# First two streams of the second convolution made by columns, projection-first groups, permuted nodes: one change to a two-layer graph kernel

## The chip, the cores and the metric

The kernel runs on the 8 NeuronCores of one Trainium2 chip, in two dies (cores 0 to 3 and 4 to 7). The batch of 16 graphs is split, two to a core, and no core talks to another. The metric is the device time in microseconds (us) of the slowest core.

## What is computed

`x` is (16, 1024, 256) and `adj` (16, 1024, 1024). Layer 0 acts on the first 25 nodes alone, in five groups `g` of them; layer 1 acts on all nodes.

```python
A = adj_g + eye;  dinv = A.sum(-1) ** -0.5;  nadj = dinv[:, :, None] * A * dinv[:, None, :]
h     = relu(nadj @ (x_g @ W1[g]) + b1[g])                 # 256 -> 512
out_g = relu(nadj @ (h @ W2[g]) + b2[g])                   # 512 -> 256
fused[:, idx_g] += softmax(fusion_w)[g] * out_g            # idx_g: nodes of group g
x = layernorm(x + fused)                                   # layer 0 ends

h = relu(bn1(conv1(x^T, kernel 1)));  h = bn2(conv2(h, kernel 17, pad 8));  x_conv = relu(h + x^T)^T
s = x @ w_se.T + b_se;  A = exp(-dist(s, s)) * adj;  x_nmp = A @ relu(x @ w_msg.T + b_msg)
out = layernorm(x + GRU([x_conv, x_nmp], x))               # layer 1
```

## The kernel before

Everything is one program with an order written out by hand for each engine: SyncE (loads, stores), GpSimd (powers, some DMA sums), ScalarE, VectorE, TensorE. A float32 product is made from three float32r products of high and low halves (`products`, L83): a "split" is a cast on ScalarE (the high half) and a subtraction on VectorE (the low half).

**Groups (layer 0).** For each group `k` there are four steps on TensorE: `U` projects (L905), `H` multiplies by the normed adjacency (L915), `S` applies `W2` (L925), `O` multiplies by the adjacency again (L934). `FILLS` gives their order and their turn on the four banks `pY`. ScalarE reads `U`, `H` and `S`; VectorE adds the bias to `O` (`bias_out`, L602), ScalarE weights it (`weight_out`, L455), VectorE adds it up (`add_out`, L612). The 25 nodes lie in 64 rows (32 for each graph).

**x.** The 16 tiles of `x` (128 nodes by 256) are normed in four phases: statistics on VectorE (`norm`, L568), power on GpSimd, `scale_x` on ScalarE (L407). Only tile 0 of each graph waits for the groups (L786). Five units of tiles are then transposed (L858), split (`high_x` L415, `low_x` L594), go through conv1 (`conv1`, 12 matmuls for each unit) and `relu_h` (L425) into `h4`. The last unit, 4, is tile 0 of both graphs.

**Convolution.** conv2 is a sum of twelve tap products `conv2(n)`, n = 0 to 11, of 36 matmuls each (24 in product 9). A product needs split taps (`taps_high` L401, `taps_low` L657 or L660) and a split stream of differences of `h4` (`stream` L667 to L692, `high_d` L466, `low_d` L632). There are nine streams; products 0 and 1 use stream 0, product 2 stream 1, product 3 stream 2. Results are taken from the banks by `first_sums` (L474), `sums` (L724 and, from product 8 on, L718 straight into `y`) and `add_up` (L733). Taps are first combined from the loaded `even` and `odd` taps (`sum_pairs`, L792 for the first, `outer_taps`, `inner_taps`). In `y` a view of one residue of the node number, of four, is taken:

```python
return y[:, co, :, :].rearrange("p b (w r) -> p b w r", r=4)[:, :, :, 2 * odd + p]
```

so that neighbours in the view stand four floats (16 bytes) apart. Before the first product VectorE makes streams 0, 1 and 2 and their low halves in whole, and stream 0 needs `relu_h` of unit 4:

```python
for k in range(1, SLOTS):
    stream(k)
for k in range(1, SLOTS):
    low_d(k)
```

**Nodes.** During products 9 to 11 the distances and messages of the first graph begin (`multiply_s`, `multiply_rows`, `multiply_msg`, `low_msg` L1451). After product 11 the gathers (`A @ msg`), then gates and the last norm follow, to the end; nothing in these stages is changed but the order of nodes in `x`, `adj` and `out`.

## Time and profile before

| | |
|---|---|
| time, median of 3 runs | 378.93 us (378.44 to 381.69) |
| profiled execution, device time | 378.04 us |
| its span on the slowest core (core 2) | 376.2 us |
| busy: TensorE, VectorE, ScalarE, GpSimd | 335.5, 289.5, 155.3, 37.0 us |
| DMA | 36.52 MB, 97 GB/s over the span |

The span runs from the first to the last instruction of a core; the time of the execution has 1.8 us more around it. Busy shares are means over stages with different limits, so the reading goes by stage: groups and x to about 61 us, conv2 to about 192 us, then gathers and gates.

### The profile page before, as it was taken

Reading aid. Unit: us, or ns where it says so; the run is one execution under the profiler, and the core shown is the slowest. Engines: PE = TensorE matmul, PEld = TensorE weight load, DVE = VectorE, ACT = ScalarE, POOL = GpSimd, SP = SyncE. Lnnn points to the kernel's source line nnn. Section 1 sums busy time; section 2 is a strip of 40 time slices with the busy share of each in tenths; the row PEclk is TensorE's granted clock in tenths of the full one; section 3 lists DMA queues with packets and bytes.
Section 4 is the critical chain, followed back from the end, with each engine's and each line's share of the span. In section 5 each row is a group of like instructions: output and inputs, shape, how many; then the busy total and the mean of one; then the engine's idle time right before and its main releaser. Section 6 shows DMA issues by size and latency. Waiting matters only on the chain.

```text
span 376.2 us, 4510 instructions; the slowest of 8 cores (367.6 to 376.2 us)
## 1 busy us (share of the span) xinstructions
PE 335.5 (89%) x1565; PEld 260.8 (69%) x1565; DVE 289.5 (77%) x523; ACT 155.3 (41%) x257; POOL 37.0 (10%) x59
## 2 busy tenths in 40 slices
PE   3989966985999998999796999998999979989992
PEld 1356655864888876658664787786888858868882
DVE  1417847899887988899999776778758777886875
ACT  1357756154436233363375534635232443231211
POOL 1122000000022101400000000000000000000342
PEclk9989978898999998999899999999899999999997
DMA  7999960000157905506456412103221231100110
GB/s 201 268 300 303 287 239 2 0 0 0 30 84 118 189 2 84 84 2 184 151 158 178 139 32 83 56 2 95 77 68 53 75 84 57 30 28 28 44 44 28
DMA packets 23311, 36.52 MB, mean 97 GB/s; under 512 B 2328, under 2 KB 15128, under 8 KB 23288
## 3 DMA queue, kind: packets, MB, share of 16 engines
q1 hardware_dynamic: 19144, 30.65, 26.8%
q0 software_dynamic: 3856, 5.51, 9.2%
q8 instruction: 12, 0.20, 0.2%
q10 hardware_dynamic: 288, 0.08, 0.1%
q14 instruction: 11, 0.09, 0.1%
HBM read 26.79 MB, written 4.19 MB: 82 GB/s over the span
## 4 chain that ended last, share of the span: by engine, by line
PE 40%; DVE 34%; issue 11%; ACT 9%; DMA 4%; SPq 1%; POOL 1%; DVEq 0%; POOLq 0%; ACTq 0%
PE f_pY L83 23%; PE f_pT L83 6%; DVE Dlo L632 4%; DMA w<-in_l_w 4%; PE f_pH L83 3%; PE f_pY L925 3%; DVE Alo L1469 3%; ACT whi L401 2%; DVE y L718 2%; DVE y L733 2%; ACT Dhi L466 2%; DVE wlo L660 2%; ACT E L1326 2%; DVE rz L1491 1%; PE f_pY L934 1%
## 5 line engine op out<-in xcount | busy, mean ns | idle before, releaser
L83 PE MATMUL f_pY<-Dhi,whi 128*128 128x512 f32 x140 | 58.2, 415 | 10.8 <-DVE wlo L657 5.3
L83 PE MATMUL f_pY<-Dlo,whi 128*128 128x512 f32 x140 | 57.1, 408 | 0.0
L83 PE MATMUL f_pY<-Dhi,wlo 128*128 128x512 f32 x140 | 56.8, 406 | 0.0
L83 PEld LDWEIGHTS f_pY<-Dhi,whi 128*128 128x128 f32 x140 | 27.6, 197 | 19.1 <-DVE wlo L657 6.5
L466 ACT CAST Dhi<-Dt 128x1036 fp32r<-128x1036 f32 x18 | 18.2, 1056 | 50.8 <-DVE Dt L689 21.8
L1463 DVE TENSOR_TENSOR E<-E,adj 128x512 f32<-128x512 f32 x32 | 22.0, 688 | 21.2 <-ACT E L1326 21.2
L83 PEld LDWEIGHTS f_pY<-Dhi,wlo 128*128 128x128 f32 x140 | 27.6, 197 | 6.9
L83 PEld LDWEIGHTS f_pY<-Dlo,whi 128*128 128x128 f32 x140 | 27.7, 198 | 6.4
L1362 ACT ACTIVATE th<-rz 128x512 f32<-128x512 f32 x16 | 10.1, 633 | 52.1 <-DVE rz L1491 52.1
L83 PE MATMUL f_pY<-Ahi,msgh 128*128 128x512 f32 x64 | 26.4, 413 | 5.5 <-DVE Alo L1469 5.3
L632 DVE TENSOR_TENSOR Dlo<-Dt,Dhi 128x1036 fp32r<-128x1036 f32 x18 | 21.4, 1233 | 6.7 <-ACT Dhi L466 6.7
L83 PE MATMUL f_pY<-Ahi,msgl 128*128 128x512 f32 x64 | 25.6, 400 | 0.0
L83 PE MATMUL f_pY<-Alo,msgh 128*128 128x512 f32 x64 | 25.5, 399 | 0.0
L1260 POOL TENSOR_TENSOR n_rstd<-n_veps,half 128x1 f32<-128x1 f32 x16 | 8.7, 545 | 152.6 <-DVE n_veps L1525 152.6
L1326 ACT ACTIVATE E<-f_pH 128x512 f32<-128x512 f32 x32 | 18.6, 592 | 11.8 <-PE f_pH L1630 11.8
L1369 ACT ACTIVATE nn<-n_arg 128x256 f32<-128x256 f32 x16 | 6.7, 418 | 39.8 <-DVE n_arg L1506 39.8
L1469 DVE TENSOR_TENSOR Alo<-E,Ahi 128x512 fp32r<-128x512 f32 x32 | 21.9, 684 | 0.0
L83 PE MATMUL f_pY<-whhh,xhi 128*128 128x512 f32 (+1 forms) x56 | 20.2, 360 | 1.9 <-DVE rz L1491 1.4
L1337 ACT CAST Ahi<-E 128x512 fp32r<-128x512 f32 x32 | 19.6, 614 | 1.4 <-DVE E L1463 1.4
L83 PEld LDWEIGHTS f_pY<-Ahi,msgh 128*128 128x128 f32 x64 | 12.2, 191 | 11.3 <-DVE Alo L1469 9.4
L83 PE MATMUL f_pY<-wihh,chi 128*128 128x512 f32 (+1 forms) x52 | 18.0, 345 | 2.0 <-DVE ylo L1476 2.0
L83 PE MATMUL f_pY<-whhl,xhi 128*128 128x512 f32 (+1 forms) x56 | 19.1, 341 | 0.0
(236 smaller groups left out, 816.5 us busy)
## 6 DMA issues: line engine op xcount, KB each, us to landing
adj<-in_adjT SPq DMA_DIRECT2D x32, 256.0 KB, 2.9
w<-in_l_w SPq DMA_DIRECT2D x10, 512.0 KB, 12.1
even<-in_conv_w SPq DMA_DIRECT2D x2, 1152.0 KB, 20.5
x<-in_x SPq DMA_DIRECT2D x4, 512.0 KB, 19.3
odd<-in_conv_w SPq DMA_DIRECT2D x2, 1024.0 KB, 20.8
y<-xlo POOLq DMA_DIRECT2D x4, 512.0 KB, 7.0
n_x<-x_scratch SPq DMA_DIRECT2D x16, 128.0 KB, 2.4
out<-outt SPq DMA_DIRECT2D x16, 128.0 KB, 2.0
```

Of the source, the lines that this page charges most:

```text
L83: last = nc.tensor.matmul(out, a, b, start=start and k == 0, stop=stop and k == len(steps) - 1)
L401: nc.scalar.activation(whi[:, n % 2], src, ACT.Copy, scale=0.5 if inner else 1.0).then_inc(wh, 1)
L466: nc.scalar.copy(Dhi[:, a, ch, :, 0:DW], Dt[:, a, ch, :, 0:DW]).then_inc(dh, 1)
L632: nc.vector.tensor_tensor(Dlo[:, a, ch, :, 0:DW], Dt[:, a, ch, :, 0:DW], Dhi[:, a, ch, :, 0:DW].bitcast(F32), ALU.subtract).then_inc(dl, 1)
L660: nc.vector.tensor_tensor(wlo[:, n % 2], src, whi[:, n % 2].bitcast(F32), ALU.subtract).then_inc(wo, 1)
L925: ins = nc.tensor.matmul(bank_of("S", k)[0:GR, 0:D], hT[:, k, e, :], w2[k][:, e, :], start=e == 0, stop=e == HC - 1)
L1260: nc.gpsimd.tensor_tensor(rstd[:, :], veps[:, :], half[:, 0:1], ALU.pow).then_inc(g_p, 1)
L1326: nc.scalar.activation(E[:, n % 4], pD[n % 2][:, :], ACT.Exp).then_inc(e_r, 1)
L1337: nc.scalar.copy(Ahi[:, n % 3], E[:, n % 4]).then_inc(ah_r, 1)
L1362: nc.scalar.activation(th[:, :], rz[:, :], ACT.Tanh, scale=0.5).then_inc(th_r, 1)
L1463: nc.vector.tensor_tensor(E[:, n % 4], E[:, n % 4], adj[:, n % 4], ALU.mult).then_inc(a_r, 1)
L1469: nc.vector.tensor_tensor(Alo[:, a], E[:, n % 4], Ahi[:, a].bitcast(F32), ALU.subtract).then_inc(alo_r, 1)
```

## The change

**Nodes are permuted** inside each tile of 128: the host lays node 4w + r at place 32r + w, in `x`, `adj` and the result. A residue of four is then a run of 32 neighbours in `x1`, `xhi`, `xlo` and `y`; `relu_h` sorts it out as it writes `h4`.

```diff
                 def y_part(co, p, odd):
 
-                    return y[:, co, :, :].rearrange("p b (w r) -> p b w r", r=4)[:, :, :, 2 * odd + p]
+                    return y[:, co, :, :].rearrange("p b (k r w) -> p (b k) r w", r=4, w=WR)[:, :, 2 * odd + p, :]
+
+                def by_tile(x):
+
+                    return x.rearrange("p (q w) -> p q w", w=WR)
...
-        "x": np.ascontiguousarray(x.reshape(B, NT, P, D).transpose(0, 2, 1, 3)),
-        "adjT": np.ascontiguousarray(adj.transpose(0, 2, 1).reshape(B, NT, P, N).transpose(0, 2, 1, 3)),
+        "x": np.ascontiguousarray(x.reshape(B, NT, WR, 4, D).transpose(3, 2, 0, 1, 4).reshape(P, B, NT, D)),
+        "adjT": np.ascontiguousarray(adj.reshape(B, NT, WR, 4, NT, WR, 4).transpose(0, 6, 5, 4, 1, 3, 2).reshape(B, P, NT, N)),
```

**Streams 0 and 1 by columns.** `EDGE` is 34; columns 34 to 258 of a stream come from tiles 1 to 7, columns 0 to 33 need tile 0. Each column part is differenced, cast and subtracted by itself, and product 0 is multiplied in two parts. Stream 2 is made in whole, its `low_d` after `inner_taps`.

```diff
+        NE, EDGE = 2, (PAD + P) // 4
+        EARLY, LATE = (EDGE, DW), (0, EDGE)
...
+                def first_difference(i, edges):
+
+                    S, to = h4[:, :, 1::2, :], Dt[:, 0]
+                    if edges == EARLY:
+                        v.wait_ge(hr, DC * (NU - 2) + i + 1)
+                        ch = slice(2 * i, 2 * i + 2)
+                    else:
+                        v.wait_ge(hr, DC * NU)
+                        ch = slice(0, 2 * DC)
+                    lo, hi = slice(*edges), slice(edges[0] + 1, edges[1] + 1)
+                    nc.vector.tensor_tensor(to[:, ch, :, lo], S[:, ch, :, lo], S[:, ch, :, hi],
+                                            ALU.subtract).then_inc(de if edges == EARLY else dla, 1)
+
+                def second_sum(p, edges):
+
+                    S, to = h4[:, :, 1::2, :], Dt[:, 1]
+                    lo, hi = slice(*edges), slice(edges[0] + 1, edges[1] + 1)
+                    if edges == EARLY:
+                        v.wait_ge(hr, DC * (NU - 1))
+                        v.wait_ge(gm, HIDDEN)
+                    one, other = (S[:, :, 1, lo], S[:, :, 0, hi]) if p == 0 else (S[:, :, 0, hi], S[:, :, 1, hi])
+                    return nc.vector.tensor_tensor(to[:, :, p, lo], one, other, ALU.add)
...
+                def conv2_early(ci):
+
+                    if ci == 0:
+                        pe.wait_ge(wo, 1)
+                        pe.wait_ge(fadd, 1)
+                    pe.wait_ge(del_, ci + 1)
+                    for co in range(DC):
+                        conv2_steps(0, ci, co, slice(EDGE, H2 // 2), ci == 0, ci == DC - 1)
+
+                def conv2_late():
+
+                    pe.wait_ge(dlal, 1)
+                    for ci in range(DC):
+                        for co in range(DC):
+                            ins = conv2_steps(0, ci, co, slice(0, EDGE), ci == 0, ci == DC - 1)
+                            if ci == DC - 1:
+                                ins.then_inc(c2, 1)
+
```

**Loads.** x is loaded in five parts between the weights of the groups; the taps come in six loads of 768 KB, 6 KB in a row for each partition, with a semaphore for each third; before they came in four loads of 1,024 and 1,152 KB, in rows of 1 KB.

```diff
+                load_w1(0)
+                sp.dma_start(small[:], t["l0_small"]).then_inc(gl, 16)
+                load_w1(1)
+                load_w1(2)
+                load_w1(3)
                 load_x(0)
+                load_w1(4)
...
+                load_w2(0)
+                load_x(1)
+                load_w2(1)
+                load_w2(2)
+                load_x(2)
+                load_x(3)
+                load_w2(3)
+                load_w2(4)
+                load_x(4)
+                for i in (0, 2, 1):
+                    sp.dma_start(even[:, i], t["conv2_w"][:, 0, i]).then_inc(wl[i], 16)
+                    sp.dma_start(odd[:, i], t["conv2_w"][:, 1, i]).then_inc(wl[i], 16)
```

**Groups.** `O` is now transposed (`sup2` is the stationary side, 64 columns for each of two halves of D), its bias is a 65th row of the matmul, ScalarE reads the bank itself (`bias_out` is gone), the sum is in `fusedT`, and `fuse` transposes it back into a bank (four transposes), from which one VectorE addition adds it to tile 0. The loads `x0T`, `small` stay first. TensorE's order:

```diff
+                for k in range(3):
+                    project(k)
+                transpose_adj(0)
+                project(3)
+                hidden(0)
+                project(4)
+                hidden(1)
+                support(0)
+                hidden(2)
+                transposes(0)
+                hidden(3)
+                support(1)
+                hidden(4)
+                support(2)
+                transposes(1)
                 conv1(0)
+                support(3)
+                group_out(0)
+                support(4)
+                group_out(1)
+                group_out(2)
+                transposes(2)
+                group_out(3)
                 conv1(1)
-                transposes(2)
                 transposes(3)
+                group_out(4)
                 conv1(2)
+                fuse(0)
+                conv1(3)
                 transposes(4)
-                conv1(3)
+                conv2_early(0)
                 conv1(4)
+                conv2_early(1)
+                conv2_late()
                 multiply_s, multiply_rows, dist, multiply_msg, nodes_late = nodes_tensor(pe)
-                for n in range(NS):
+                for n in range(1, NS):
```

Every transpose goes to `pT` and every conv1 to `pH`, so unit e waits for unit e - 1 to be read. VectorE's order from the first `add_out` on (before it: the adjacency, norm 0, norm 1, w1lo, low_x(0), softmax of the weights, norm 2, norm 3, low_x(1), coefficients):

```diff
-                v.wait_ge(wl, 32 * DC)
-                v.wait_ge(gm, len(ACT_FILLS))
+                nc.vector.tensor_scalar(wsm[:, :], wexp[:, :], wrec[:, :], None, ALU.mult).then_inc(sm, 1)
+                add_out(1)
+                v.wait_ge(wl[0], 32)
                 nc.vector.tensor_tensor(taps(1, 0), taps(0, 0), taps(2, 0), ALU.add).then_inc(gs0, 1)
                 low_x(2)
-                low_x(3)
                 v.wait_ge(gs0, 1)
                 nc.vector.tensor_copy(whi[:, 0], tap_source(0)[0]).then_inc(wh, 1)
+                add_out(2)
+                low_x(3)
+                add_out(3)
+                add_out(4)
+                v.wait_ge(fm, 1)
+                v.wait_ge(x_ld[4], 16)
+                nc.vector.tensor_tensor(x1[:, :, 0, :], x1[:, :, 0, :], bank_of("F", 0)[:, :].rearrange("p (b d) -> p b d", b=B),
+                                        ALU.add).then_inc(fadd, 1)
+                v.wait_ge(fadd, 1)
+                norm(4)
+                v.wait_ge(pads, 2)
+                v.wait_ge(gm, PROJECTED)
+                first_difference(0, EARLY)
+                taps_low(0)
+                low_early(0, 0)
+                first_difference(1, EARLY)
+                second_sum(0, EARLY).then_inc(de, 1)
                 low_x(4)
-                taps_low(0)
-                v.wait_ge(pads, 3)
-                stream(0)
+                second_sum(1, EARLY).then_inc(de, 1)
+                low_early(0, 1)
                 sum_pairs(2)
+                low_early(1, 0)
+                first_difference(0, LATE)
+                low_early(1, 1)
+                low_late(0)
+                second_sum(0, LATE)
+                second_sum(1, LATE).then_inc(dla, 1)
                 v.wait_ge(gs, 1)
                 taps_low(1)
                 sum_pairs(1)
                 outer_taps(0)
+                low_late(1)
                 v.wait_ge(gs, 2)
-                for k in range(1, SLOTS):
-                    stream(k)
-                for k in range(1, SLOTS):
-                    low_d(k)
                 inner_taps(0, 0)
+                stream(2)
+                taps_low(2)
                 inner_taps(0, 1)
+                low_d(2)
                 for n in range(NS):
                     if n > 2:
```

ScalarE's order from `weight_out(0)` on (before it: four `read_sup1`, `relu_group(0)`, `read_sup1(4)`, `scale_x(0)`, `relu_group(1)` and `(2)`, `read_sup2(0)`, `w1hi`, `high_x(0)`, `scale_x(1)`, Exp, `high_x(1)`, `read_sup2(1)`, `relu_group(3)` and `(4)`, `scale_x(2)`, `read_sup2(2)` and `(3)`). Exp of the weights was the first activation before:

```diff
+                weight_out(0)
+                relu_h(0)
+                weight_out(1)
+                read_sup2(4)
+                weight_out(2)
+                scale_x(3)
+                high_x(2)
+                relu_h(1)
+                high_x(3)
                 weight_out(3)
                 weight_out(4)
-                scale_x(2)
-                relu_h(0)
-                high_x(2)
-                scale_x(3)
-                high_x(3)
-                relu_h(1)
-                high_x(4)
                 relu_h(2)
                 relu_h(3)
+                high_early(0, 0)
+                scale_x(4)
+                high_x(4)
+                high_early(0, 1)
+                for i in range(DC):
+                    high_early(1, i)
                 relu_h(4)
-                high_d(0)
+                high_late(0)
                 taps_high(1)
-                for k in range(1, SLOTS):
-                    high_d(k)
+                high_late(1)
                 for n in range(NS):
                     if n in (1, 2):
                         first_sums(n - 1)
                     if n == NS - 2:
                         hi_rows(0, 0)
+                    if n == 2:
+                        high_d(2)
                     if 1 <= n < NS - 1:
                         taps_high(n + 1)
                     if n in STREAM_AT:
```

## Rows read from the trace of the kernel before

**Rows 1.** The list of cores: span and mean granted TensorE clock.

```profile
core 2: 376.2 us, clock 0.958
core 3: 367.6 us, clock 0.975
```

**Rows 2.** The waits of TensorE, 65 to 200 us: us in total, times, longest.

```profile
PE f_pY L83 <- DVE wlo L657: 5.3, 1, 5.3
...
PE f_pT L83 <- DVE mt L1451: 2.3, 1, 2.3
PE f_pY L83 <- DVE wlo L660: 1.8, 1, 1.8
```

**Rows 3.** Busy time by stretch: length, then PE, PEld, DVE, ACT, POOL (instructions), granted clock, DMA.

```profile
57.27:90.74 33.47, 24.46 (x101) 19.98 (x101) 29.98 (x23) 16.33 (x20) 0.00 (x0) 0.91 0.00 0
90.74:182.15 91.41, 87.24 (x369) 67.54 (x368) 83.19 (x82) 36.28 (x39) 12.20 (x11) 0.97 0.46 90
...
100.00:140.80 40.80, 40.80 (x176) 32.56 (x174) 36.12 (x36) 16.23 (x15) 6.56 (x6) 1.00 0.57 97
140.80:152.80 12.00, 10.18 (x38) 8.04 (x38) 10.88 (x13) 3.41 (x3) 2.89 (x2) 0.86 0.49 71
```

**Rows 4.** VectorE in order of time, 48 to 102 us: start, length, instruction, idle before.

```profile
49.43 1.76 DVE L792 TENSOR_TENSOR pairs<-even,odd 128x1536 f32<-128x1536 f32 x1 [2.70 <-DMA odd<-in_conv_w]
...
57.27 0.85 DVE L594 TENSOR_TENSOR xlo<-f_pY,xhi 128x256 fp32r<-128x256 f32 x2 [3.35 <-ACT xhi L415]
...
89.06 1.76 DVE L657 SCALAR_TENSOR_TENSOR wlo<-pairs,whi 128x1536 fp32r<-128x1536 f32 x1 [0.49 <-ACT whi L401]
...
101.99 1.75 DVE L660 TENSOR_TENSOR wlo<-even,whi 128x1536 fp32r<-128x1536 f32 x1
```

**Rows 5.** VectorE in order of time, 124 to 212 us.

```profile
140.83 1.75 DVE L660 TENSOR_TENSOR wlo<-odd,whi 128x1536 fp32r<-128x1536 f32 x1
...
182.15 0.67 DVE L1451 TENSOR_TENSOR mt<-f_pT,bmsg 128x512 f32<-128x512 f32 x1
```

**Rows 6.** VectorE by line and form: busy, mean ns of one, idle before.

```profile
L718 DVE SCALAR_TENSOR_TENSOR y<-f_pY,scale,y 128x512 f32<-128x512 f32 x8 | 8.7, 1130 | 0.0
...
L724 DVE TENSOR_TENSOR Y<-Y,f_pY 128x512 f32<-128x512 f32 x8 | 5.0, 682 | 0.0
```

**Rows 7.** VectorE in order of time, 0 to 40 us.

```profile
16.59 1.41 DVE L568 BATCH_NORM_STATS2 stats<-x 128x6 f32<-128x256 f32 x4 [3.36 <-DMA x<-in_x]
...
29.09 1.41 DVE L568 BATCH_NORM_STATS2 stats<-x 128x6 f32<-128x256 f32 x4 [0.38 <-DMA x<-in_x]
```

**Rows 8.** The chain that ended last, 20 to 62 us: start, length, work.

```profile
20.50 3.55 PE f_pY L925 x8
24.05 1.03 PE f_pY L915 x8
25.08 1.87 PE f_pY L925 x8
...
32.84 1.02 PE f_pT L858 x8
...
41.57 2.99 PE f_pH L83 x12
...
59.70 0.73 PE f_pH L83 x6
```

**Rows 9.** ScalarE in order of time, 0 to 90 us.

```profile
1.65 1.28 ACT L489 ACT_TABLE_LOAD   x1 [1.65 <-PEq L1813]
...
43.61 3.05 ACT L407 ACTIVATE x<-x,offset,rstd 128x256 f32<-128x256 f32 x6
...
76.59 2.02 ACT L466 CAST Dhi<-Dt 128x1036 fp32r<-128x1036 f32 x2 [7.53 <-DVE Dt L689]
...
80.81 1.08 ACT L474 ACTIVATE M<-f_pY 128x512 f32<-128x512 f32 x2
```

**Rows 10.** TensorE in order of time, the first gather.

```profile
191.95 0.50 PE L83 MATMUL f_pY<-Ahi,msgh 128*128 128x512 f32 x1
```

More of the change, by code:

```diff
@@ new lines, in whole_program @@
+        tap_units = [Region(nc, f.taps.end + k * unit, unit) for k in range(4)]
+        x1 = Region(nc, f.sums.end, 4 * B * NT * D).sb("x1", [P, B, NT, D])
+        w1_places = [hi_places[0], hi_places[0], hi_places[1], hi_places[1], lo_places[0]]
+        w1 = [place.sb(f"w1_{k}", [P, DC, DH]) for k, place in enumerate(w1_places)]
+        w2_places = [p_place, p_place, pair_units, pair_units, pair_units]
+        w2 = [place.sb(f"w2_{k}", [P, HC, D])[:, :, :] for k, place in enumerate(w2_places)]
@@ L373, in _ @@
                                         half[:, 0:2 * DC], ALU.pow).then_inc(pows, 1)
-                for ph in range(1, 4):
+                for ph in range(2, NPH):
                     rstd_of(ph)
@@ L487, in _ @@
                 act.dma_start(b1[:], t["l0_b1"]).then_inc(b1l, 16)
+                act.dma_start(fw_all[:], t["l0_fw"]).then_inc(b1l, 16)
+                act.dma_start(nadjT[GR:GR + 1], t["l0_member"]).then_inc(b2l, 16)
+                act.dma_start(sup2[GR:GR + 1], t["l0_b2"]).then_inc(b2l, 16)
+                act.wait_ge(b1l, 32)
+                for k in range(4):
+                    read_sup1(k)
+                relu_group(0)
+                read_sup1(4)
+                scale_x(0)
+                relu_group(1)
@@ new lines, in group_out, with fuse, conv2_steps @@
+                    ins.then_inc(om, 1)
+                def fuse(k):
+                    pe.wait_ge(fr_g, NG - 1)
+                    bank_free("F", k)
+                    for b in range(B):
+                        for c in range(DC):
+                            ins = nc.tensor.transpose(bank_of("F", k)[:, b * D + c * P:b * D + (c + 1) * P],
+                                                      fusedT[:, c, b, :], ident[:, :])
+                    ins.then_inc(fm, 1)
+                def conv2_steps(n, ci, co, ws, start, stop):
```

374 lines of the change are left out of this document (186 added, 188 removed).

## The prediction

> **What bounds the kernel now.** The list of cores comes first: core 2 sets the time at 376.2 us, core 3 is through in 367.6 [rows 1]. I follow core 2, since its profile is the one shown. Next come the waits of TensorE in the convolution: 5.3 us for the split taps of product 2, 1.8 for those of product 8, 2.3 for the biased message `mt`, which VectorE reaches only after all its sums [rows 2]. All three name VectorE. The table of stretches says why: from 57.27 to 90.74 VectorE is busy 29.98 of 33.47 us, from there to 182.15 it is busy 83.19 of 91.41, and its gaps are short waits for ScalarE's casts. Between its waits TensorE runs without a gap, 176 matmuls in 40.8 us at a granted clock of 1.00 (2.4 GHz), a pitch of 0.233 us; behind the wait of product 8 the stretch has 0.86 [rows 3]. So in conv2 VectorE bounds and TensorE is close behind. Ahead of conv2 the order of time shows VectorE idle for 2.70 us until the taps are loaded and for 3.35 us until unit 4 is cast, and only then, at 57.27, does it start to work without pause [rows 4]. Two things can save time: VectorE's unbroken work starts earlier, or it becomes less.
>
> **Part 1: loads.** I count bytes in SyncE's order. The first x load ends a sum of 3,314 KB and was there at 16.6 us, the second load of x ends 6,810 KB and was there at 29.1 [rows 7]: 280 KB a us. `w2_0` ends 4,090 KB before and after the change, so support 0 still starts at 20.5 [rows 8]. After the change x load 1 ends 4,602 KB (22 us), x load 4 ends 7,674 (32), the first pair of taps 9,210 (38), the last 12,282 (49 to 51; before, all taps were there at 49.4 [rows 4]). VectorE asks for the first pair behind `add_out(1)`, by the walk below at about 41, and for the last at about 66. The wait of 2.70 us is gone; what covers it is 3 us of slack, and beyond that each us late costs one.
>
> **Part 2: groups.** TensorE works them in its new order without a wait of mine over 0.2 us, so its sum is the time. From 20.5: support 0 3.55 (at the lower clock, as before), four supports at 1.87, three hiddens at 1.03 [rows 8]: 14.1. `O` changes from 256 columns to twice 64; half a hidden, 0.52, is the nearest row, five are 2.6. Transposes of units 0 to 3 are 28 at 1.02 / 8, 3.6; conv1 of units 0 and 1 is 12 matmuls of 512 columns each, 2.8 by the pitch, 5.6; unit 2 has three quarters of the columns, 2.1; `fuse` is four transposes, 0.5 [rows 3, 8]. Sum 28.5, end 49.0. Queued on ScalarE are `scale_x` (3.05 for six tiles, 1.5 for three [rows 9]), `high_x`, `relu_h` and the reads; its longest run, from `high_x(1)` at 32.9 to `read_sup2(3)`, is 4.9 us and meets support 3 at 37.6. VectorE loses `bias_out`, and its `add_out` (now 128 by 128) hides behind conv1. Then the addition to tile 0 takes 0.7 and the statistics of two tiles some 1.4 (1.41 for four tiles [rows 7] and the small instructions), so VectorE's unbroken work starts at 51.2, not at 57.3. The new order ends the groups no earlier than the old one; what pays is that nothing waits after them.
>
> The first activation was Exp and the trace has a single table load, 1.28 us at the start [rows 9]; now a copy comes first and Exp tenth or later, so a second load may stand before `high_x(1)`. It would push relu 3 and support 3 by about 1 us; I take 0 in the sum and 0 to 1.5 for the range. The Trainium skill (ScalarE: Activation LUTs, What ACT_TABLE_LOAD costs) puts every switch to a different set at 2.66 us with its drain; by it the sum would be some 2 us worse, if a copy selects another set than Exp. No row before shows a switch.
>
> **Part 3: streams by columns.** The work of VectorE's stretch from 57.27 to 90.74 stays: the low half of unit 4, taps 0 to 3, streams 0 to 2, the pair sums. It is 29.98 us [rows 3]; streams 0 and 1 take thirteen instructions for eight, at most 0.1 us each more, so 30.4, and 81.6 if nothing waits. TensorE: conv1(3) ends at 51.4, transposes(4) wait for `scale_x(4)` to 54.3, a gap after which I count 1.8 us for the lower clock (product 8 with its wait of 1.8 fills 12.0 us, of which 8.4 are its 36 matmuls at the pitch [rows 2, 3]). The first column part, 18 matmuls of 444 columns (3.6), ends at 60.7, conv1(4) (two times 0.73 [rows 8]) at 62.2, the second part at 65.8. The last part is 36 matmuls of 68 columns: by columns 1.1 us, by the row of 256 columns (0.12 each [rows 8]) 4.3; I take 2.9, nearer to the row, as a weight load goes with each. Product 1 runs from 68.7 to 77.1, and product 2 follows it at once: the wait of 5.3 us is gone. In its place stands another: ScalarE makes `high_d(2)` only behind `first_sums(1)`, which needs product 1, and behind it in VectorE's queue stand `low_d(2)` and the taps of product 3. 77.1 + 0.6 for the last read + 1.0 for the first half of the cast [rows 9] + 2.4 for `low_d` + 1.7 for the taps [rows 4] is 82.8; with a little for semaphores 83.0. Before, that point was 90.74: **7.7 us gained**.
>
> **Part 4: permuted nodes.** The 20 updates of `y` take 1,130 ns for 512 elements, an addition of the same size without the stride of 16 bytes 682 [rows 6]. Their views are now runs of 32. No row has such a run: the price is between 682 and 1,130, and I take 682, since inside a run the neighbours adjoin as in that row. That is 0.45 each. Two stand before the taps of product 8 (0.9), sixteen before `mt` (7.2), four behind it (1.8). The Trainium skill (SBUF — State Buffer, Door 1: The DMA port swizzle) says that accesses within one 16-byte line of SBUF run at full bandwidth and that each step to a new line costs; a run of 32 floats has four accesses to a line, the old view one. By it the sum is the same as mine, and the rival without gain falls away.
>
> **The sum.** The taps of product 8 are there at 142.58 before [rows 5], now at 142.6 - 7.7 - 0.9 = 134.0. TensorE could be there at 77.1 + 6 x 8.4 = 127.5, so it still waits in sum 6.5 us on the way (products 4, 6 and 8), and product 8 starts 8.6 us earlier. From there to the first gather, 191.95 [rows 10], nothing of TensorE's changes but the wait for `mt`: VectorE gets there at 182.15 - 7.7 - 7.2 = 167.2 [rows 5], TensorE at 134.0 + 37.9 = 171.9 (before it waited its 2.3 us until 182.8, 40.2 us after product 8 began). The 2.3 us and the 1.8 us of lower clock behind them are gained too: 12.7. During the gathers VectorE still sets the pace until its last `y` update, so I count the four of them: 14.5. The span becomes 376.2 - 14.5 = 361.7, the execution (1.8 more) 363.5, the median of the runs, 0.9 above the profiled one before, **364.4**; I say 364.
>
> **Rivals.** (A) The runs of 32 cost as much as the stride. Then product 8 gains 7.7, `mt` comes at 174.5 against TensorE's 172.8, so that its wait stays, and the gain is 7.7: 371.2. For it: no row shows such runs; against: plain additions run at 1.1 to 1.3 ns an element in every form shown [rows 4, 6]. (B) The groups come 5 us later: they go through four engines with one bank pair `pT` and one `pH` for all units, each unit waits for the one before to be read, and my walk leaves ScalarE slacks of 0.5 to 2 us; the column parts then do not do what they are made for, as tile 0 is late for both. All of it goes to the front of VectorE's work: gain 9.5, 369.4. (C) Better: VectorE never holds TensorE behind product 2. From 88.6 to 191.95 TensorE stood or ran slow for 1.8 at the start, 3.6 at product 8 and 4.1 at `mt`; without them the first gather is at 77.1 + 93.8 = 170.9, with part 4 a gain of 22.8, 356.1; with narrow matmuls at 1.1 us 354.3. (D) Slower: TensorE falls to the lower clock and stays there through the groups, since their instructions are short and the waits many. The 25 us behind support 0 double: 389. It decides from 14.5 us of work done at 1.2 GHz; before, the same kind of work ran from 24 us on at full rate [rows 8], which speaks against it.
>
> **How the numbers follow.** Forecast (359 to 368) 0.55; B 0.14; A 0.13; C (354 to 359) 0.09; D 0.05; nothing gained, with several of these at once, 0.04. A change within 1% (3.8 us) can't be told from none. The range runs from C with its cheap end, 354.5, to a little beyond A, 372. Faster 0.91, within 1% 0.04, slower 0.05.
>
> **What would show it.** Part 1: the first pair sum has no wait for a DMA. Part 2: the addition to tile 0 at 49 to 51 us. Part 3: product 0 starts at 55 to 57, product 2 follows product 1 without a gap, taps 3 done near 83. Part 4: `y` updates near 680 ns. Sum: first gather near 179, from there to the end 1.8 us less than the 184.2 of before. I am wrong if product 0 starts after 60, if y updates stay above 900 ns, or if TensorE waits for VectorE over 10 us between products 2 and 11.

## The result, and the profile of the changed kernel

The changed kernel takes **366.6 us** (median of 4 runs, 365.73 to 371.67) against 378.69 us (378.33 to 381.69): a ratio of 0.9685, with its 95% interval 0.9641 to 0.973. The forecast was 364.0 with a range of 354.5 to 372, so size and sign held. The gain is 12.1 us, 14.5 were forecast.

The list of cores of the changed kernel (span, mean granted TensorE clock) already says something that the median does not:

```profile
core 0: 361.4 us, clock 0.985
...
core 5: 364.1 us, clock 0.976
core 6: 360.6 us, clock 0.985
```

The spread over the cores is 3.5 us. Before it was 8.6, with cores 2, 4 and 6 at 375 to 376 and core 3 at 367.6 [rows 1]. Some 5 us of the gain in the metric are these slow cores coming level, as will be seen.

On core 5, TensorE's waits from 65 to 200 us (total, times, longest):

```profile
PE f_pY L85 <- DVE wlo L755: 4.6, 3, 1.9
...
PE f_pY L85 <- DVE Alo L1624: 3.0, 6, 0.9
...
PE f_pT L1764 <- ACT ss L1453: 1.6, 2, 1.2
...
PE f_pY L85 <- DVE wlo L752: 1.0, 1, 1.0
```

The wait of 5.3 us for product 2 and that of 2.3 us for `mt` [rows 2] are gone. The busy time by stretch of core 5 (columns as in [rows 3]):

```profile
49.90:85.48 35.58, 31.72 (x150) 27.62 (x150) 30.10 (x31) 16.59 (x22) 2.56 (x2) 0.86 0.06 22
85.48:175.00 89.52, 82.39 (x363) 63.70 (x363) 80.06 (x87) 39.04 (x44) 9.91 (x11) 1.00 0.43 91
```

VectorE has 30.10 us of work up to the taps of product 3 (forecast 30.4) but needs 35.58 for it. Its order of time says where most of these 5.5 us go: 1.85 to `relu_h(4)` (the activation that fills `h4` for unit 4) and 3.46 to ScalarE's cast `Dhi`.

```profile
40.57 1.75 DVE L871 TENSOR_TENSOR pairs<-even,odd 128x1536 f32<-128x1536 f32 x1
...
47.95 0.69 DVE L881 TENSOR_TENSOR x<-x,f_pY 128x512 f32<-128x512 f32 x1 [0.75 <-PE f_pY L1044]
...
49.89 1.09 DVE L694 TENSOR_TENSOR Dt<-h 128x900 f32<-128x900 f32 x1
...
62.86 0.44 DVE L694 TENSOR_TENSOR Dt<-h 128x272 f32<-128x272 f32 x1 [1.85 <-ACT h L459]
...
81.46 2.39 DVE L727 TENSOR_TENSOR Dlo<-Dt,Dhi 128x1036 fp32r<-128x1036 f32 x2 [3.46 <-ACT Dhi L511]
83.80 1.76 DVE L752 SCALAR_TENSOR_TENSOR wlo<-pairs,whi 128x1536 fp32r<-128x1536 f32 x1
85.48 2.32 DVE L762 TENSOR_TENSOR Pt<-h 128x2080 f32<-128x2080 f32 x1
...
170.68 0.68 DVE L1606 TENSOR_TENSOR mt<-f_pT,bmsg 128x512 f32<-128x512 f32 x1
```

ScalarE in order of time, same core, shows what the 3.46 us are. The cast of `Dhi` for stream 2 stands in its queue behind the last read of product 1 (`M`, L519), which waits for TensorE. The first line, of earlier, is the one table load:

```profile
11.67 1.28 ACT L470 ACT_TABLE_LOAD   x1 [11.67 <-PE f_pY L1003]
...
77.80 0.60 ACT L519 ACTIVATE M<-f_pY 128x512 f32<-128x512 f32 x1 [3.84 <-PE f_pY L85]
79.88 0.60 ACT L519 ACTIVATE M<-f_pY 128x512 f32<-128x512 f32 x1 [1.49 <-PE f_pY L85]
80.38 2.00 ACT L511 CAST Dhi<-Dt 128x1036 fp32r<-128x1036 f32 x2
```

And TensorE in order of time, core 5, shows why product 1 ended late, at 79.9: matmuls of 68 columns start 0.11 us apart, and the first wide ones behind them 0.43 us apart, later ones 0.23 (the levels of 1.2 and 2.4 GHz). The last line is the first gather.

```profile
65.89 0.28 PE L85 MATMUL f_pY<-Dhi,wlo 128*128 128x68 f32 x1
66.00 0.28 PE L85 MATMUL f_pY<-Dhi,whi 128*128 128x68 f32 x1
...
69.69 0.64 PE L85 MATMUL f_pY<-Dhi,whi 128*128 128x512 f32 x1
70.12 0.63 PE L85 MATMUL f_pY<-Dlo,whi 128*128 128x512 f32 x1
...
73.41 0.39 PE L85 MATMUL f_pY<-Dhi,whi 128*128 128x512 f32 x1
73.65 0.39 PE L85 MATMUL f_pY<-Dlo,whi 128*128 128x512 f32 x1
...
181.39 0.50 PE L85 MATMUL f_pY<-Ahi,msgh 128*128 128x512 f32 x1 [0.54 <-DVE Alo L1624]
```

Last, VectorE by line and form (busy, mean ns, idle before): the update of `y` costs 741 ns, 1,130 before; the plain addition is as it was, 682 before [rows 6].

```profile
L810 DVE SCALAR_TENSOR_TENSOR y<-f_pY,scale,y 128x512 f32<-128x512 f32 x8 | 5.6, 741 | 0.0
...
L816 DVE TENSOR_TENSOR Y<-Y,f_pY 128x512 f32<-128x512 f32 x8 | 4.9, 679 | 0.0
```

**How the kernels are compared below.** In many executions of every kernel two or four cores showed a granted clock near 0.90 and took some 4 to 12 us longer, so the spans below are those of the other cores alone. They are pooled over the executions of a kernel: "median span" is their median, "slowest" the median of each execution's slowest one. The kernel before has 371.3, 371.2 and 370.8 in its three sets of executions (slowest 374.9, 374.3, 374.4), the changed kernel 362.6, 362.9 and 363.1, so a kernel repeats within some 0.5 us, and I read nothing into less than 1 us. The ratio, with its 95% interval, is that of whole executions, each timed by the slowest of all its eight cores; where the cell is empty, no ratio is on record. No execution of before_both had all eight cores among the pooled ones, hence its 0.988 beside a median span that is 8.8 us lower.

The last two columns are read from the one profiled execution of each kernel: when the first gather starts, and how long it is from there to the end of the span, both as medians of the same cores. They part what an edit does ahead of the gathers from what happens behind them.

| kernel | cores | median span | slowest | ratio to before | first gather | from there |
|---|---|---|---|---|---|---|
| kernel before, second set | 102 | 371.2 | 374.3 | | 187.6 | 182.4 |
| changed kernel, first set | 30 | 362.6 | 364.0 | 0.9685 [0.9641, 0.973] | 179.9 | 182.7 |
| after_again | 28 | 362.9 | 363.6 | | 180.1 | 182.8 |
| after_third | 28 | 363.1 | 364.5 | 0.965 [0.9572, 0.9727] | 179.6 | 182.8 |
| all_taps_awaited | 78 | 370.9 | 374.8 | 0.9972 [0.9939, 1.0005] | 188.0 | 182.8 |
| streams_whole | 30 | 365.4 | 366.9 | 0.9726 [0.9667, 0.9785] | 184.1 | 181.3 |
| first_product_whole | 26 | 364.0 | 365.8 | 0.9764 [0.9689, 0.9838] | 183.0 | 181.2 |
| before_loads | 58 | 368.2 | 370.4 | 0.9864 [0.9803, 0.9925] | 185.8 | 182.4 |
| before_permuted | 30 | 364.1 | 367.3 | 0.9767 [0.9709, 0.9824] | 183.2 | 182.6 |
| before_both | 22 | 362.4 | 363.9 | 0.988 [0.9837, 0.9923] | 181.3 | 181.2 |
| interleaved_late | 28 | 360.8 | 362.5 | 0.9683 [0.9587, 0.978] | 178.7 | 182.0 |
| cast_first | 30 | 358.9 | 360.2 | | 177.0 | 181.2 |
| cast_and_interleave | 26 | 359.6 | 360.8 | | 177.1 | 182.7 |
| cast_interleave_pairs | 26 | 359.1 | 360.8 | | 176.6 | 182.0 |

Core by core, the last column has two values for the kernels with permuted nodes, 181.0 to 181.4 us and 182.6 to 182.9; a median between them has cores of both kinds. The difference is TensorE's clock. On the cores with the longer time the granted clock falls some 70 us behind the first gather (about 0.7 over five us), on the others it does not fall there. In the changed kernel it falls on all eight cores, in before_both on none of the four compared. This 1.5 us is in the spans, and some of the comparisons below turn on it.

### The profile page after: what moved, and what is told of

It reads as the page before. It is cut to its first block, busy times and chain, and to the rows that moved or that the text cites. A ratio compares the mean times of both kernels' runs of the same rounds, so it can differ in the third digit from the quotient of the medians.

```text
span 364.1 us, 4603 instructions; the slowest of 8 cores (360.6 to 364.1 us)
## 1 busy us (share of the span) xinstructions
PE 329.7 (91%) x1605; PEld 260.8 (72%) x1605; DVE 277.4 (76%) x525; ACT 153.8 (42%) x259; POOL 36.9 (10%) x61
## 4 chain that ended last, share of the span: by engine, by line
PE 52%; DVE 27%; issue 9%; ACT 7%; DMA 2%; POOL 1%; POOLq 0%; DVEq 0%; SPq 0%; ACTq 0%
PE f_pY L85 32%; PE f_pT L85 6%; PE f_pH L85 4%; DVE Alo L1624 3%; PE f_pY L1003 3%; DVE Dlo L727 3%; PE f_pY L1023 3%; ACT Dhi L511 2%; DVE wlo L755 2%; DMA w<-in_l_w 2%; ACT E L1481 2%; PE f_pY L1013 1%; DVE rz L1646 1%; DVE Dt L774 1%; PE f_pT L956 1%
## 5 line engine op out<-in xcount | busy, mean ns | idle before, releaser
L85 PE MATMUL f_pY<-Dhi,whi 128*128 128x512 f32 (+2 forms) x152 | 60.9, 401 | 5.6 <-DVE wlo L755 4.6
L85 PE MATMUL f_pY<-Dlo,whi 128*128 128x512 f32 (+2 forms) x152 | 59.8, 394 | 0.0
L85 PE MATMUL f_pY<-Dhi,wlo 128*128 128x512 f32 (+2 forms) x152 | 59.6, 392 | 0.0
L85 PEld LDWEIGHTS f_pY<-Dhi,whi 128*128 128x128 f32 x152 | 29.7, 195 | 13.6 <-DVE wlo L755 6.2
L85 PEld LDWEIGHTS f_pY<-Dhi,wlo 128*128 128x128 f32 x152 | 29.7, 195 | 6.3
L85 PEld LDWEIGHTS f_pY<-Dlo,whi 128*128 128x128 f32 x152 | 29.7, 195 | 6.0 <-issue 0.2
L511 ACT CAST Dhi<-Dt 128x1036 fp32r<-128x1036 f32 x14 | 14.1, 1055 | 41.4 <-DVE Dt L777 14.3
L727 DVE TENSOR_TENSOR Dlo<-Dt,Dhi 128x1036 fp32r<-128x1036 f32 x14 | 16.7, 1234 | 10.2 <-ACT Dhi L511 10.2
L85 PE MATMUL f_pY<-whhh,xlo 128*128 128x512 f32 (+1 forms) x56 | 19.2, 343 | 0.0
## 6 DMA issues: line engine op xcount, KB each, us to landing
w<-in_l_w SPq DMA_DIRECT2D x10, 512.0 KB, 12.7
```

Source lines behind the costliest of these rows:

```text
L85: last = nc.tensor.matmul(out, a, b, start=start and k == 0, stop=stop and k == len(steps) - 1)
L511: nc.scalar.copy(Dhi[:, a, ch, :, 0:DW], Dt[:, a, ch, :, 0:DW]).then_inc(dh, 1)
L727: nc.vector.tensor_tensor(Dlo[:, a, ch, :, 0:DW], Dt[:, a, ch, :, 0:DW], Dhi[:, a, ch, :, 0:DW].bitcast(F32), ALU.subtract).then_inc(dl, 1)
```

## Experiments: where the lost 2.4 us went

My first theory was that the missing part of the gain is lost ahead of product 3: 1.1 us to narrow matmuls, 1.5 to the low clock behind them, both passed on to VectorE through ScalarE's queue. The rival was that this stretch has slack and the loss lies elsewhere.

**after_again and after_third**: the changed kernel as it is, for the comparison.

> The changed kernel itself, as the measure for the edits of it that run on the same chip. Both theories: 0.9685 of before, within 0.4%.

> The changed kernel again, as the measure for this chip: undisturbed cores 362 to 364 us, 0.969 of before.

They gave 362.9 and 363.1 us, the first set 362.6.

**cast_first** takes ScalarE's cast of stream 2 and of the taps ahead of the reads of product 1:

```
-                    if n in (1, 2):
-                        first_sums(n - 1)
+                    if n == 1:
+                        first_sums(0)
...
                     if 1 <= n < NS - 1:
                         taps_high(n + 1)
+                    if n == 2:
+                        first_sums(1)
```

> Edit: ScalarE makes high_d(2) and taps_high(3) ahead of first_sums(1). Theory (a queue on ScalarE behind product 1 is what VectorE waits 3.46 us for): that wait shrinks to about the 1.1 us of other casts, low_d(2) starts at 78 instead of 81.5 us, taps 3 are done near 83.2 instead of 85.5, the waits of TensorE at products 4 to 6 (1.88, 1.20, 0.98 us) lose 2 us or more, the time falls by 2 to 3 us (0.6 to 0.8%). Rival (TensorE bounds here, its own late product 1 sets the rest): VectorE is earlier but the time moves less than 1 us.

Measured: 358.9 us, 4.0 less than after_again, beyond what either theory gave. Core 0 of it, VectorE in order of time:

```profile
73.84 1.75 DVE L746 TENSOR_TENSOR pairs<-pairs 128x1536 f32<-128x1536 f32 x1
75.51 2.38 DVE L729 TENSOR_TENSOR Dlo<-Dt,Dhi 128x1036 fp32r<-128x1036 f32 x2
77.81 1.75 DVE L754 SCALAR_TENSOR_TENSOR wlo<-pairs,whi 128x1536 fp32r<-128x1536 f32 x1
79.47 2.32 DVE L764 TENSOR_TENSOR Pt<-h 128x2080 f32<-128x2080 f32 x1
```

and core 0 of the changed kernel:

```profile
78.60 2.39 DVE L727 TENSOR_TENSOR Dlo<-Dt,Dhi 128x1036 fp32r<-128x1036 f32 x2 [1.90 <-ACT Dhi L511]
80.94 1.76 DVE L752 SCALAR_TENSOR_TENSOR wlo<-pairs,whi 128x1536 fp32r<-128x1536 f32 x1
82.62 2.32 DVE L762 TENSOR_TENSOR Pt<-h 128x2080 f32<-128x2080 f32 x1
```

The wait is gone. Over the profiled cores the point at which the taps of product 3 are done comes 2.9 us earlier in the median (81.1 for 84.0), and so does the first gather (177.0 for 179.9): here every microsecond ahead of product 3 counts in full. A further 1.5 us arise behind the first gather (181.2 for 182.7 us from there to the end), where nothing was edited. Here is the stretch of 30 us that holds the difference, first of the changed kernel, core 0 (clock behind the POOL column), then of cast_first:

```profile
230.00:260.00 30.00, 28.22 (x150) 24.34 (x149) 23.10 (x52) 11.41 (x22) 1.08 (x2) 0.94 0.22 62
```

```profile
226.87:256.87 30.00, 28.22 (x163) 24.53 (x162) 23.05 (x51) 11.38 (x21) 1.08 (x2) 1.00 0.21 62
```

TensorE stands for 1.78 us in either; in the one its clock falls behind the gap, on all eight cores near 250 us, in the other on none of the six cores compared. So 1.5 us of the gain in span are the clock, which this edit moved but did not aim at, and 2.9 us are what it was made for, as its theory of 2 to 3 had it.

ScalarE's cast is free of product 1 now, but the split taps of product 3 are not: `taps_high(3)` still waits until product 1 has read its taps. On cores 0, 3, 6 and 7 that wait ends before VectorE asks. On cores 1 and 2, where product 1 ran late at the lower clock (below), VectorE stands 1.1 us. This is core 1 of cast_first:

```profile
80.86 1.76 DVE L754 SCALAR_TENSOR_TENSOR wlo<-pairs,whi 128x1536 fp32r<-128x1536 f32 x1 [1.10 <-ACT whi L435]
```

**interleaved_late** puts the 36 matmuls of 68 columns in two portions of 18, with nine wide ones of product 1 between them; the number of matmuls stays:

```
-                conv2_late()
+                first_two()
...
+                    pe.wait_ge(dlal, 1)
+                    conv2_late(0)
+                    pe.wait_ge(wo, 2)
+                    conv2_steps(1, 0, 0, whole, True, False)
+                    conv2_late(1)
+                    conv2_steps(1, 0, 1, whole, True, False)
...
```

> Edit: the 36 late matmuls of product 0 (68 columns) are put in two portions of 18 between the wide matmuls of product 1. Theory (the narrow matmuls take 3.95 us, and behind them the first 8 matmuls of product 1 run at 0.427 us a piece, the lower of the two clocks, which costs 1.5 us): no matmul of product 1 at 0.427 us, product 1 ends near 78.5 instead of 79.9, the time falls by 1 to 1.5 us. Rival (the lower clock comes from something else, such as the wait ahead of transposes(4)): the same eight slow matmuls appear and the time is unchanged.

Measured: 360.8 us, 2.1 less. In the profiled execution of the changed kernel, cores 2 to 5 ran 7 or 8 wide matmuls behind the narrow ones at 0.43 us each and cores 0, 1, 6 and 7 none; in this one it was none of eight. With the profiles of after_again and after_third the fall is there on 15 of 24 cores; with the narrow ones in portions, in this kernel and in the two versions at the end, on none of 24. Core 0 of the changed kernel, for the contrast with core 5 above, behind the same run of narrow matmuls:

```profile
68.38 0.48 PE L85 MATMUL f_pY<-Dhi,whi 128*128 128x512 f32 x1
68.70 0.40 PE L85 MATMUL f_pY<-Dlo,whi 128*128 128x512 f32 x1
```

So the fall is real, costs 1.5 us where it comes, and comes on somewhat more than half of the cores. The first gather is 1.2 us earlier than in the changed kernel (178.7 for 179.9), within the 1 to 1.5 of the theory; the rest of the 2.1 is again the clock behind the gathers, which does not fall on three of the six cores compared.

**first_product_whole** makes product 0 in one piece when stream 0 is complete, but keeps the streams in columns:

```
-                conv2_early(0)
                 conv1(4)
-                conv2_early(1)
-                conv2_late()
+                pe.wait_ge(fadd, 1)
...
-                for n in range(1, NS):
+                for n in range(NS):
```

> Edit: product 0 is multiplied in one piece when all columns of its stream are there; the streams are still made by columns. Theory (the split multiplication is worth only what it puts into TensorE's pause): product 0 runs from 64.7 to about 74.5 with slow matmuls at its start, product 1 ends near 83 instead of 79.9, taps 3 come 3 us later and the time rises by 2 to 3.5 us. Rival (VectorE alone sets the pace, TensorE has slack in the start of the convolution): less than 1 us.

Measured: 364.0 us, 1.1 more (slowest core 2.2 more). Product 0 then starts at 62.7 us on core 0, behind a wait of 3.5. In the span this looks like less than the 2 to 3.5 us that I had put on the early start. Ahead of the gathers it is what the theory said: taps 3 are done 3.0 us later in the median (87.1 for 84.1), the first gather starts 3 us later (183.0 for 179.9). Behind it the time is 181.2 for 182.7, as the clock does not fall there on any of the four cores compared. The kernel also does without the narrow matmuls; their share was not measured alone.

## Experiments: what the gain is made of

**before_permuted** makes the permutation of the nodes, and with it the runs of 32, in the kernel before. It leaves out one thing that a usable kernel needs: the rows of layer 0 are still added to the first 25 places, which now hold other nodes, so its output is not the reference's. The changed kernel places them rightly, through the columns of `fusedT`.

```
-.rearrange("p b (w r) -> p b w r", r=4)[:, :, :, 2 * odd + p]
+.rearrange("p b (k r w) -> p (b k) r w", r=4, w=WR)[:, :, 2 * odd + p, :]
...
-x.reshape(B, NT, P, D).transpose(0, 2, 1, 3)
+x.reshape(B, NT, WR, 4, D).transpose(0, 3, 2, 1, 4)
...
```

> Edit: the kernel before with the permuted nodes alone (layouts of x, adj and out, relu_h, the views of y); the fused rows of layer 0 are added to the first 25 places, so to other nodes than the reference's. Theory (20 updates of y lose 0.39 us each, 743 against 1130 ns, and the mt wait of TensorE goes with them): y updates at 743 ns, first gather 4 to 6 us earlier, time 5 to 7.5 us less (1.3 to 2.0%). Rival (TensorE is close behind, so most of VectorE's saving becomes idle time): 1 to 3 us less.

**before_loads** brings the taps in three pieces in the order of use, each with its semaphore and in rows of 6 KB, in the kernel before:

```
-                for i in range(DC):
-                    sp.dma_start(even[:, i, :, :], t["conv2_w"][:, i, 0::2, :]).then_inc(wl, 16)
-                    sp.dma_start(odd[:, i, 0:TAPS // 2, :], t["conv2_w"][:, i, 1::2, :]).then_inc(wl, 16)
+                for i in (0, 2, 1):
+                    sp.dma_start(even[:, i], t["conv2_w"][:, 0, i]).then_inc(wl[i], 16)
+                    sp.dma_start(odd[:, i], t["conv2_w"][:, 1, i]).then_inc(wl[i], 16)
...
-                v.wait_ge(wl, 32 * DC)
+                v.wait_ge(wl[0], 32)
```

> Edit: the kernel before with the tap loads alone as in the change (six loads of 768 KB, 6 KB a partition, a semaphore for each third). Theory (low_x(2), and with it the rest of x, stands behind the first pair sum, which waits 2.70 us for all taps on the slow cores): that wait goes, conv2 starts 3 to 4 us earlier on the slow cores and 1 on the quick ones, the slowest core gains 3 to 4 us (0.8 to 1.1%). Rival (the late scaling of tile 0 sets the start of conv2): under 1 us.

**before_both** has both edits, and like before_permuted adds the rows of layer 0 to other nodes:

> Edit: permuted nodes and tap loads together in the kernel before (layer 0 added to other nodes, as in the kernel with permuted nodes alone). If the parts are independent, the time is the sum of the two, 8 to 11 us less (2.2 to 2.9%), which leaves 1 to 4 of the 12.1 us for group order and streams by columns. Rival (the parts share one pace, and the streams by columns bring half of it): 4 to 7 us less.

Measured: 364.1 us for the nodes (7.1 less), 368.2 for the loads (3.0 less; slowest core 3.9), **362.4 for both** (8.8 less; slowest core 10.4). The changed kernel has 362.9 and 363.6. In the span these two edits alone make all of the gain, and the new order of the groups and the columns together add nothing that can be measured.

The last two columns of the table say what this zero is made of. Up to the first gather the changed kernel is 1.4 us ahead (179.9 for 181.3). Behind it it takes 1.5 us more (182.7 for 181.2), because the clock falls there. This is the stretch of core 6 of before_both that lies as far behind the first gather (180.33) as the one of the changed kernel shown above; TensorE is busy for the same 28.22 us, at a granted clock of 1.00 and not 0.94:

```profile
231.76:261.76 30.00, 28.22 (x163) 24.55 (x162) 23.04 (x51) 11.39 (x21) 1.08 (x2) 1.00 0.20 63
```

So the new order and the columns are worth some 1.4 us where they act, read from one execution of each kernel, in which the cores lie 2 to 3.5 us apart. And before_both is a bound rather than a rival version, since placing the rows of layer 0 rightly in it has a price that was not measured.

**all_taps_awaited** goes the other way: in the changed kernel the first pair sum waits for all taps.

```
-                v.wait_ge(wl[0], 32)
+                for i in range(3):
+                    v.wait_ge(wl[i], 32)
```

> Edit: the changed kernel, where VectorE waits for all six tap loads ahead of the first pair sum, at 40.6 us. Theory (loads end near 50 us by their bytes; the order of loads and the three semaphores hide them): VectorE stands there until about 50, and the time rises by 7 to 9 us (2 to 2.5%). Rival (the loads are long there): unchanged.

Measured: 370.9 us, 8.0 more, all of it ahead of the first gather (188.0 for 179.9). The first pair sum then waits 3.4 to 9.9 us for its DMA and starts at 44.3 to 49.9 us. On four of the eight cores all taps are there only after 49 us, although their rows are of 6 KB, as late as on core 2 of the kernel before [rows 4]. So the longer rows alone would not have removed the wait everywhere; how much of it they, the order and the semaphores each take was not measured. Core 7 of it, VectorE in order of time:

```profile
49.94 1.76 DVE L872 TENSOR_TENSOR pairs<-even,odd 128x1536 f32<-128x1536 f32 x1 [9.91 <-DMA odd<-in_conv_w]
```

What such a wait does can be seen within one execution of the kernel before. Core 2 waits 2.70 us for the taps [rows 4], and so do cores 4 and 6; core 3 does not:

```profile
45.72 1.75 DVE L792 TENSOR_TENSOR pairs<-even,odd 128x1536 f32<-128x1536 f32 x1
47.46 1.02 DVE L594 TENSOR_TENSOR xlo<-f_pY,xhi 128x384 fp32r<-128x384 f32 x2
49.83 1.02 DVE L594 TENSOR_TENSOR xlo<-f_pT,xhi 128x384 fp32r<-128x384 f32 x2 [1.35 <-ACT xhi L415]
...
51.82 0.76 DVE L594 TENSOR_TENSOR xlo<-f_pY,xhi 128x256 fp32r<-128x256 f32 x2
```

On core 3 the low half of unit 4 is at 51.82, on core 2 at 57.27. Of these 5.45 us, 0.93 are there at the addition to tile 0 (43.78 and 44.71); the rest, 4.5, comes of a wait of 2.70. The low halves of units 2 and 3 stand behind it in VectorE's queue, and conv1 needs them, so TensorE stands 3.64 us ahead of conv1 on core 2 and 0.93 on core 3: 2.7 more. Then the granted clock is at 0.50 on core 2 from 52 to 57 us, and at 1.00 on core 3. From the first matmul of that conv1 to the transposes of unit 4 it is 3.97 us on core 2 and 2.18 on core 3, for the same twelve matmuls: 1.8 more, and 4.5 together. TensorE in order of time, core 2 and then core 3:

```profile
52.23 0.66 PE L83 MATMUL f_pH<-xhi,w1hi 128*128 128x384 f32 x1 [3.64 <-issue]
...
56.20 1.05 PE L858 MATMUL f_pY<-ident,x 128*128 128x128 f32 x4
```

```profile
48.59 0.41 PE L83 MATMUL f_pH<-xhi,w1hi 128*128 128x384 f32 x1 [0.93 <-issue]
...
50.77 0.60 PE L858 MATMUL f_pY<-ident,x 128*128 128x128 f32 x4
```

In before_both, core 6 (VectorE in order of time) is as core 3:

```profile
43.69 0.68 DVE L791 TENSOR_TENSOR x<-x,fused 25x512 f32<-25x512 f32 x1
...
45.63 1.75 DVE L797 TENSOR_TENSOR pairs<-even,odd 128x1536 f32<-128x1536 f32 x1
...
51.72 0.76 DVE L594 TENSOR_TENSOR xlo<-f_pY,xhi 128x256 fp32r<-128x256 f32 x2
```

**streams_whole** keeps the loads, the nodes and the new order of the groups, and makes streams 0 to 2 and product 0 in whole, as before:

```
-        NE, EDGE = 2, (PAD + P) // 4
+        NE, EDGE = 0, (PAD + P) // 4
...
-                first_difference(0, EARLY)
...
+                stream(0)
...
+                for k in range(1, SLOTS):
+                    stream(k)
+                for k in range(1, SLOTS):
+                    low_d(k)
```

> Edit: the changed kernel with streams 0 to 2 made in whole and product 0 in one piece, as before; loads, permuted nodes and the new group order stay. With the kernel before plus loads and permuted nodes near the changed kernel on undisturbed cores (362.4 against 362.9 us), the rest of the change nets nothing. Theory (the new group order ends tile 0 some 3 to 4 us later, 47.7 against 43.7 us for the addition, and the column parts win that back): stream 0 starts near 59, taps 3 are done near 88, undisturbed cores take 366 to 369 us, 3 to 6 more than the changed kernel. Rival (neither does anything): 362 to 364.

Measured: 365.4 us. This splits the sum in two. The new order of the groups costs 3.0 us in the span (365.4 for 362.4) and 2.8 up to the first gather (184.1 for 181.3). The columns win back 2.3 to 2.5 in the span (363.1 or 362.9 for 365.4), but 4.2 up to the first gather (179.9 for 184.1); the difference is the clock behind the gathers, which falls on two of the eight cores of streams_whole and on all eight of the changed kernel. Core 4 of it, VectorE in order of time, shows both:

```profile
46.97 0.69 DVE L887 TENSOR_TENSOR x<-x,f_pY 128x512 f32<-128x512 f32 x1 [0.75 <-PE f_pY L1040]
...
53.80 0.85 DVE L659 TENSOR_TENSOR xlo<-f_pT,xhi 128x256 fp32r<-128x256 f32 x2 [3.14 <-ACT xhi L450]
57.08 2.45 DVE L776 TENSOR_TENSOR Dt<-h 128x1036 f32<-128x1036 f32 x2 [2.43 <-ACT h L460]
```

Tile 0 is added at 46.97, 3.3 us later than in before_both, and VectorE then stands 5.6 us for want of unit 4. The columns fill this time with the streams of tiles 1 to 7. That is what they are good for. Whether they would pay in the old order too was not tried.

## Experiments: two versions beyond

**cast_and_interleave** has the edits of cast_first and interleaved_late; **cast_interleave_pairs** also forms the half sums of stream 3 (`Pt`) ahead of the low half of stream 2, where VectorE once waited:

```
                 inner_taps(0, 1)
+                nc.vector.tensor_tensor(Pt[:, :, :, :], h4[:, :, 0::2, 0:PQ], h4[:, :, 1::2, 0:PQ], ALU.subtract).then_inc(pr, 1)
                 low_d(2)
```

> Edit: ScalarE makes high_d(2) and taps_high(3) ahead of first_sums(1), and the late matmuls of product 0 lie between wide ones of product 1. Alone they gave 4.0 and 2.1 us on undisturbed cores. Theory (one is a wait of VectorE, the other TensorE's, and both lie ahead of the VectorE-bound part): together 4.5 to 6 us, median of undisturbed cores 357 to 358.5. Rival (the second is hidden once the first is gone): 358.9, as the first alone.

> Edit: as the kernel with both edits, and VectorE makes the differences Pt of stream 3 (2.3 us) ahead of low_d(2), while it waits for ScalarE. Theory (VectorE still waits up to 1 or 2 us there and at taps 3): 0.5 to 1.5 us less than with both edits. Rival (low_d(2) gates product 3, and is now 2.3 us later): unchanged or slower by up to 1 us.

Measured: 359.6 and 359.1, no better than cast_first alone at 358.9. Up to the first gather they are level with it too (177.1 and 176.6 for 177.0). The waits of 1.1 us on cores 1 and 2 of cast_first say that the end of product 1 still matters where the clock falls, so the portions should have won something there; why it does not show was not settled. The lower clock behind `transposes(4)` also lasts longer on some cores than on others, to 58.6 us on core 0 of cast_and_interleave and to 56.6 on core 3 of cast_first, which is as large a difference.

**cast_first is the simplest of three that can't be told apart**: 4.0 us under the changed kernel and 12.4 under the one before in the median span. Its best execution took 361.95 us, against 365.13 and 376.53 for the best of the two others in the same set; no ratio with an interval is on record for it.

## Why the prediction was right, and where it was not

**Part 1 (loads): right, and undersized.** The first pair sum stands at 40.57 us and waits for nothing on six cores, 0.4 and 1.6 us on two; x load 1 was there at 23.4 (forecast 22). I counted the wait of 2.70 us; on the slow cores it was worth 4.5, as the clock falls behind it, and in the changed kernel waiting for all taps costs 8.0. I named what is queued behind the waits that the change adds, but did not do so for the one that it takes away.

**Part 2 (groups): times right, worth wrong.** Tile 0 was added at 47.95 (49.0 worked out), VectorE's unbroken work began at 49.89 (51.2), and a single table load showed, so the feared second one cost nothing, and no run here shows what a switch of tables costs. But "the new order ends the groups no earlier than the old one" was too kind: it ends them 3.5 us later in the median of the cores (47.7 for 44.1). Most of the gain that I booked here, 57.3 to 51.2, belongs to part 1: core 6 of before_both starts the same work at 51.7 in the old order. I read only core 2, in which one cause, the taps, looked like two. Core 3, in the same profile, would have told them apart.

**Part 3 (columns): the mis-sized terms.** `transposes(4)` start at 53.9 (forecast 54.3), product 0 at 54.7 (55 to 57), conv1(4) ends at 62.1 (62.2), the second part at 65.75 (65.8). Then "I take 2.9, nearer to the row" for the 36 narrow matmuls: they took 3.95. And 1.5 us of low clock behind them were not in the sum at all. Product 1 ended 2.8 late, and the chain that I had named (read, cast, `low_d`, taps) passed it on: the taps of product 3 were done at 85.5, not 83.0, a gain of 5.3 on this comparison instead of 7.7. That accounts for most of the 2.4 us which the total lacks. On the four cores without the low clock they were done at 82.0 to 84.0. Product 2 did follow product 1 at once.

**Part 4 (nodes): right.** 741 ns is far nearer to 682 than to 1,130; each update saves 0.39 us for 0.45. `mt` is at 170.7 for 167.2, the 2.5 us of product 3 and sixteen times 0.06, and TensorE does not wait for it. The first gather is 10.6 us earlier (12.7 forecast; 2.1 of the 2.5 us lost ahead of product 3 arrive there), and from there to the end it is 182.7 us for 184.2, 1.5 of 1.8. This compares two cores on which the clock falls there; cores without that fall have 181.2 in before_both for 182.3 in the kernel before, a gain of 1.1. The Trainium skill (SBUF — State Buffer, Door 1: The DMA port swizzle) has accesses within one 16-byte line at full bandwidth. The row of 741 ns agrees with that but for the last 60 ns. The kind of instruction is not their reason, since the same one on plain neighbours takes 682 ns (`msgl`, L1611); what their reason is stays open.

**Rivals.** A (runs as dear as the stride) falls by the 741 ns. B (groups 5 us later than walked) falls by the place of tile 0, which is 1 us ahead of the walk. C did not come: TensorE still waits 5.6 us for taps. D falls: the mean clock is 0.976 to 0.985.

So the total was near for reasons that were partly swapped: the loads did more, the groups did harm, the columns repaired it. That these errors nearly cancelled was luck. Of the gain of 12.1 us in the profiled executions' slowest cores, the median core has 7.4 (370.0 to 362.6). The other 4.7 are slow cores coming level, in two parts. Up to the first gather the slow core gains 10.6 and the median 7.7, as cores 2, 4 and 6 no longer wait for their taps. Behind it the slow core gains 1.5 and the median loses 0.3: before, the clock fell 70 us behind the first gather on cores 2, 4 and 6 alone (184.1 or 184.2 us to the end, 182.2 to 182.4 on the others), now it falls on all. Why these cores had their taps later than the others in that execution was not tried.

## What to carry to other kernels

Read a second core before costing a wait: where one core waits for a DMA and another does not, their difference is the price of that wait with everything queued behind it and with the clock that it costs, here 4.5 us for 2.7. Test the parts of a large change one by one on the old kernel: the two plain ones held nearly all of the gain, and two elaborate ones all but cancelled. Compare at a point inside the kernel and not only at its end: 1.5 us of clock in a stretch that no edit touched hid a third of what the columns gain. And when a producer's piece is cut into columns, look in each engine's queue for the next instruction that still waits for the whole: one cast moved ahead of a read was worth 2.9 us up to the first gather, all of the cutting 4.2.

## What the runs showed of the hardware

A matmul of 68 columns costs nearly what one of 256 does: 0.111 us for 0.120 at the same clock, each with its own weights. Behind 36 of them, 3.95 us in which TensorE never stood idle, the granted clock fell to the lower level (0.43 us for a matmul of 512 columns) on four cores of eight and not on the others, though these ran the same instructions (15 of 24 in three executions); in two portions with wide ones between, on none of 24. The clock behind a gap of 1.78 us, some 70 us behind the first gather, likewise fell or did not, with the same busy time: on all eight cores of the changed kernel, on none of the compared ones of cast_first and before_both. Such a fall is worth 1.5 us each time, more than several of the edits here. Behind a pause of 3.64 us it cost 1.8: twelve matmuls of 384 columns took 3.97 us, and 2.18 where the pause was 0.93 and the clock stayed up. A strided operand of VectorE in steps of 16 bytes costs 1,130 ns for 512 elements, in runs of 32 neighbours 741, and the plain addition beside it 682.
